# State-space layer: decays made ahead of the scan loop, gate on ScalarE, correction on GpSimd, two tiles between the parts of a step, inputs split in the stage in front

## The edit

The Fourier part's tail and this stage share a new object, ScanFront. The high and low halves of the projection weights are made in the Fourier part's first block; the halves of the inputs, and the dt products, in its tail. In the setup, the decay matrices of all 16 tiles are made: a triangle scaled by dt·A, written for even tiles by GpSimd and for odd ones by ScalarE, a product with the other triangle on TensorE (one of 512 columns in place of four of 128), and the exponential on ScalarE. In the scan block the gate is one Silu on ScalarE in place of a Tanh there and a product on VectorE; the correction and its factor move from VectorE to GpSimd; G is written to two banks, and multiplied with the decay in two halves; the products of a tile come two steps behind its projection and its turning one step; buffers get two to four copies.

```diff
+                if front:
+                    for g in range(G):
+                        front.gpsimd(pool, g)
 
...
 
 
-def l0_ffn(c):
+def l0_ffn(c, front):
...
+                nc.scalar.activation(front.WI[:, 0, :], w("win", 0, 1024), ACT.Copy).then_inc(front.wi_high, 1)
...
+            @block.gpsimd
+            def _(pool):
+                pool.wait_ge(front.wi_high, 1)
+                nc.gpsimd.tensor_tensor(front.WI[:, 1, :], w("win", 0, 1024), front.WI[:, 0, :].bitcast(F32), ALU.subtract)
...
+    def tensor(self, pe, g, base):
+        pe.wait_ge(self.c.nt_ready, base + g + 1)
+        for t in range(GT * g, GT * g + GT):
+            last = self.c.nc.tensor.matmul(self.bank[:, H1 * t:H1 * t + H1], self.c.NT[0][:, P * t:P * t + P],
+                                           self.c.w("win", 1024, H1), start=True, stop=True)
+        last.then_inc(self.dt_made, 1)
...
+    def scalar(self, act, g, base):
+        gs = slice(GW * g, GW * g + GW)
+        act.wait_ge(self.c.nt_ready, base + g + 1)
+        self.c.nc.scalar.activation(self.NS[:, 0, gs], self.c.NT[0][:, gs], ACT.Copy).then_inc(self.ns_high, 1)
+
+    def gpsimd(self, pool, g):
+        gs = slice(GW * g, GW * g + GW)
+        pool.wait_ge(self.ns_high, g + 1)
+        self.c.nc.gpsimd.tensor_tensor(self.NS[:, 1, gs], self.c.NT[0][:, gs], self.NS[:, 0, gs].bitcast(F32), ALU.subtract)
...
+        ED = sb("s_ED", [P, NT_TILES, 512])
...
-                    for t in range(NT_TILES):
-                        last = mm(PS[0][:, H1 * t:H1 * t + H1], NTI[:, P * t:P * t + P], w("win", 1024, H1),
-                                  start=True, stop=True)
-                    last.then_inc(dt_made, 1)
...
+                    pe.wait_ge(mask_ready, 2)
+                    for t in range(NT_TILES):
+                        if t >= 3:
+                            pe.wait_ge(pair_read, t - 2)
+                        mm(up_bank[t % 3][:, :], IDB[:, :], MKB[:, :, :], start=True, stop=False)
+                        pe.wait_ge((up_even, up_odd)[t % 2], t // 2 + 1)
+                        mm(up_bank[t % 3][:, :], w("below"), UP[t % 4][:, :, :], start=False, stop=True).then_inc(pair_made, 1)
...
-                    for g in range(G):
-                        gs = slice(GW * g, GW * g + GW)
-                        nc.scalar.activation(NS[:, 0, gs], NTI[:, gs], ACT.Copy).then_inc(ns_high, 1)
+                    act.wait_ge(dt_ready, 1)
...
+                    def scaled(t):
+                        if t >= 4:
+                            act.wait_ge(pair_made, t - 3)
+                        for h in range(H1):
+                            last = nc.scalar.activation(UP[t % 4][:, h, :], w("upper"), ACT.Copy,
+                                                        scale=DTA[:, H1 * t + h:H1 * t + h + 1])
+                        last.then_inc(up_odd, 1)
+
+                    scaled(1)
...
+                    for t in range(NT_TILES):
+                        if t % 2 == 0 and t + 3 < NT_TILES:
+                            scaled(t + 3)
+                        act.wait_ge(pair_made, t + 1)
+                        nc.scalar.activation(ED[:, t, :], up_bank[t % 3][:, :], ACT.Exp).then_inc(pair_read, 1)
...
                 @block.gpsimd
                 def _(pool):
-                    pool.wait_ge(wi_high, 1)
-                    nc.gpsimd.tensor_tensor(WI[:, 1, :], w("win", 0, 1024), WI[:, 0, :].bitcast(F32), ALU.subtract)\
...
+                    pool.wait_ge(dt_ready, 1)
+                    for t in range(0, NT_TILES, 2):
+                        if t >= 4:
+                            pool.wait_ge(pair_made, t - 3)
+                        nc.gpsimd.tensor_tensor(UP[t % 4][:, :, :], rep(w("upper"), H1),
+                                                DTA[:, H1 * t:H1 * t + H1].unsqueeze(2).to_broadcast([P, H1, P]),
+                                                ALU.mult).then_inc(up_even, 1)
...
+            gbank = (PS[4], PS[5])
...
+            steps = range(NT_TILES + 3)
...
+                        t = i - 2
+                        if live(t):
+                            pe.wait_ge(tb_copied, t + 1)
                             if t:
-                                pe.wait_ge(zx_copied, t)
-                                pe.wait_ge(tz_ready, t)
+                                pe.wait_ge(ge_ready, 2 * t)
+                            for q in range(2):
+                                for r in range(2):
+                                    last = mm(gbank[r][:, P * q:P * q + P], TB[t % 2][64 * r:64 * r + 64, P * q:P * q + P],
+                                              TB[t % 2][64 * r:64 * r + 64, 256 + P * q:256 + P * q + P],
+                                              start=True, stop=True)
+                            last.then_inc(g_made, 1)
...
-                        if 1 <= i <= NT_TILES:
-                            t = i - 1
...
-                                if h == 1:
-
-                                    last.then_inc(g_half, 1)
-                                    pe.wait_ge(g_half, t + 1)
...
-                            mm(db[:, :], IDB[:, :], MKB[:, :, :], start=True, stop=False)
-                            for h in range(H1):
-                                last = mm(db[:, P * h:P * h + P], SL[:, h, :], w("upper"), start=False, stop=h == H1 - 1)
-                            last.then_inc(decay_made, 1)
...
+                        t = i - 2
+                        if live(t):
...
+                            for pair in range(2):
+                                mm(yb[:, 256 + P * pair:256 + P * pair + P],
+                                   rsel(R[t % 3], 0)[:, 2 * pair:2 * pair + 2, :].rearrange("p h n -> p (h n)"),
+                                   XD[t % 3][:, 2 * pair:2 * pair + 2, :].rearrange("p h n -> p (h n)"),
+                                   start=(pair == 0), stop=True, skip_group_check=True)
...
+                            pe.wait_ge(ge_ready, 2 * t + 2)
...
+                                at = 256 * (h % 2) + P * (h // 2)
+                                last = mm(yb[:, 64 * h:64 * h + 64], GE[t % 2][:, at:at + P], XW[t % 3][:, h, :],
...
+                        t = i - 3
+                        if live(t):
...
-                            if t >= 2:
-                                act.wait_ge(yg_ready, t - 1)
-                                act.wait_ge(xw_ready, t - 1)
-                                act.wait_ge(sg_ready, t - 1)
-                            av(ZX[t % 2][:, :], zb[:, :], ACT.Copy).then_inc(zx_copied, 1)
-                            av(TZ[t % 2][:, :], zb[:, 0:256], ACT.Tanh, scale=0.5).then_inc(tz_ready, 1)
...
-                            av(ED[t % 2][:, :], db[:, :], ACT.Exp).then_inc(decay_read, 1)
...
+                                act.wait_ge(xc_ready, t - 2)
+                            av(XR[t % 3][:, :], zb[:, 256:512], ACT.Copy).then_inc(xr_copied, 1)
+                            if t >= 4:
+                                act.wait_ge(yg_ready, t - 3)
+                            av(SG[t % 4][:, :], zb[:, 0:256], ACT.Silu).then_inc(sg_ready, 1)
...
-                            gt(SL[:, :, :], rep(w("below"), H1), DTA[:, hs].unsqueeze(2).to_broadcast([P, H1, P]),
-                               ALU.mult).then_inc(sl_ready, 1)
...
+                        t = i - 1
+                        if live(t):
+                            pool.wait_ge(cc_ready, t + 1)
+                            if t >= 2:
+                                pool.wait_ge(xc_ready, t - 1)
+                            gt(CE[t % 2][:, :], CC[t % 3][:, :], CD[:, H1 * t:H1 * t + H1], ALU.mult).then_inc(ce_ready, 1)
...
+                            gt(XC[t % 3][:, :, :], heads(XR[t % 3]),
+                               CE[t % 2][:, :].unsqueeze(2).to_broadcast([P, H1, 64]), ALU.mult).then_inc(xc_ready, 1)
...
+                        t = i - 2
+                        if live(t):
+                            v.wait_ge(g_made, t + 1)
...
+                            for r in range(2):
+                                tt(GE[t % 2][:, 256 * r:256 * r + 256].rearrange("p (q s) -> p q s", q=2),
+                                   gbank[r][:, 0:256].rearrange("p (q s) -> p q s", q=2),
+                                   ED[:, t, :].rearrange("p (q r s) -> p q r s", q=2, r=2)[:, :, r, :], ALU.mult)\
+                                    .then_inc(ge_ready, 1)
+                        t = i
+                        if live(t):
                             v.wait_ge(proj_made, t + 1)
...
-                        if 1 <= i <= NT_TILES:
-                            t = i - 1
...
-                            tt(GE[:, :], gb[:, :], ED[t % 2][:, :], ALU.mult).then_inc(ge_ready, 1)
-                            xh = ZX[t % 2][:, 256:512].rearrange("p (h n) -> p h n", h=H1)
-                            v.wait_ge(zx_copied, t + 1)
```

(164 more changed lines are left out.)

113 lines of the change are left out of this document (33 added, 80 removed).

## The program it belongs to

```
z, x, B, C, dt = split(norm(h) @ W_in);  dt = softplus(dt + dt_bias);  A = -exp(A_log)
B, C = rope(B, C; angle = cumsum(dt) * freq)
w_s  = trapezoid weight of dt;   H_t = exp(dt_t A) H_(t-1) + w_t B_t x_t^T      (per head)
y_t  = C_t H_t - (C_t . B_t) cd_t x_t
out  = rmsnorm(y * silu(z)) @ W_out
```

## Where the time went without the edit

| | us |
|---|---|
| median of 3 runs | 1049.7 (1044.71 to 1053.59) |
| the profiled execution, its own time | 1047.37 |
| its span in the profile | 1045.5 |
| VectorE busy | 620.0 (59%) |
| TensorE busy | 592.3 (57%) |
| GpSimd busy | 416.4 (40%) |
| ScalarE busy | 376.8 (36%) |

### One profiled run, no edit

One profiled execution on the slowest core, in us unless ns is written; L12 is line 12 of the kernel. 1 busy time (PEld: TensorE's weight loads), 2 busy tenths in 40 slices (PEclk: granted clock), 3 DMA queues, 4 the chain that ended last, 5 costly groups with the idle time before them and its releaser, 6 DMA issues. The chain is left out here.

```text
span 1045.5 us, 12232 instructions
## 1 busy us (share of the span) xinstructions
PE 592.3 (57%) x3375; PEld 481.9 (46%) x3383; DVE 620.0 (59%) x1878; ACT 376.8 (36%) x1017; POOL 416.4 (40%) x448
## 2 busy tenths in 40 slices
PE   1950341788885411757019013849994333699965
PEld 1420341576665311656014012637773232699965
DVE  2589437688885440745577984245997548244433
ACT  3565443233342400535352005441111511355522
POOL 2005231455553323645350103139991311577621
PEclk9985555899998555979559556968996555799986
DMA  5600000000000004978100000000000000899934
GB/s 204 176 1 0 1 1 0 0 1 1 1 1 1 1 18 130 299 251 269 47 1 0 0 0 1 1 0 1 1 0 1 23 18 0 297 331 317 323 115 121
DMA packets 48291, 77.25 MB, mean 74 GB/s; under 512 B 5416, under 2 KB 29488, under 8 KB 48096
## 3 DMA queue, kind: packets, MB, share of 16 engines
q1 hardware_dynamic: 43088, 61.44, 18.3%
q0 software_dynamic: 4848, 10.75, 3.1%
q10 hardware_dynamic: 288, 4.28, 1.0%
HBM read 61.58 MB, written 14.87 MB: 73 GB/s over the span
## 5 line engine op out<-in xcount | busy, mean ns | idle before, releaser
L219 POOL TENSOR_TENSOR RSTD<-VPE,MHALF 128x4 f32<-128x4 f32 x72 | 82.1, 1140 | 293.3 <-DVE VPE L173 247.2
L255 PE MATMUL PS<-W,XNW 128*128 128x128 f32 x128 | 33.1, 410 | 191.1 <-ACT XNW L240 101.9
L255 PEld LDWEIGHTS PS<-W,XNW 128*128 128x128 f32 x128 | 21.8, 208 | 200.4 <-ACT XNW L240 189.9
L1966 DVE SCALAR_TENSOR_TENSOR x_GG<-PS,x_W,x_GE 128x128 f32<-128x128 f32 x156 | 44.0, 345 | 67.7 <-ACT x_GE L1932 67.6
L1888 PE MATMUL PS<-x_XT,x_W 128*128 128x128 f32 x624 | 78.4, 280 | 0.0
L1888 PEld LDWEIGHTS PS<-x_XT,x_W 128*128 128x128 f32 x624 | 75.2, 197 | 0.0
L240 ACT ACTIVATE XNW<-X,NMR,RSTD 128x128 f32<-128x128 f32 x128 | 52.7, 481 | 37.5 <-POOL NMR L221 37.5
L1646 POOL TENSOR_TENSOR h_PR<-h_QK 128x1024 f32<-128x1024 f32 x32 | 61.0, 1927 | 6.6 <-ACT h_QK L1617 6.6
L1586 PE MATMUL PS<-h_PR,W 128*128 128x256 f32 x256 | 62.2, 398 | 1.3 <-POOL h_PR L1646 1.3
L1932 ACT ACTIVATE x_GE<-PS,x_W 128x128 f32<-128x128 f32 x156 | 44.6, 368 | 50.0 <-PE PS L1888 50.0
L1586 PEld LDWEIGHTS PS<-h_PR,W 128*128 128x128 f32 x256 | 48.3, 196 | 15.2 <-POOL h_PR L1646 5.2
(11 more groups left out here) (391 smaller groups left out, 1774.4 us busy)
## 6 DMA issues: line engine op xcount, KB each, us to landing
x_W<-in_l3w SPq DMA_DIRECT2D x39, 512.0 KB, 4.1
m_WE<-in_l1w SPq DMA_DIRECT2D x46, 321.0 KB, 4.1
x_W<-in_l3w SPq DMA_DIRECT2D x39, 260.0 KB, 5.6
W<-in_pack ACTq DMA_DIRECT2D x1, 3603.5 KB
b_rows<-ZERO SPq DMA_DIRECT2D x1, 2967.0 KB, 17.1
m_XB<-b_rows SPq DMA_DIRECT2D x23, 129.0 KB, 4.1
x_YR<-y_rows SPq DMA_DIRECT2D x8, 256.0 KB, 4.8
s_rows<-ZERO SPq DMA_DIRECT2D x1, 1518.0 KB, 7.6
```

The costliest lines, as they stand in the source:

```text
L219: c.nc.gpsimd.tensor_tensor(c.RSTD[:, sl, :], c.VPE[:, sl, :], c.MHALF[:, 0:GT], ALU.pow).then_inc(c.rstd_ready, 1)
L255: last = c.nc.tensor.transpose(bank[:, P * j:P * j + P], c.XN[:, GT * g + j, :], c.w("ident"))
L1966: nc.vector.scalar_tensor_tensor(GG[i % 2][:, k, :], x1_bank[i % 2][:, NSL * k:NSL * k + NSL], W2[i % NB][:, KC * D + k:KC * D + k + 1], G ...
```

## A guess before measuring

VectorE and its ring of handoffs with TensorE were taken to bound the scan loop. From 1049.7 us, minus 37 for sixteen steps, plus 3 filling and 7 for a later sine, it predicted 1023 us, between 1010 and 1040.

## Timing with the edit

New time over old: 0.9639, so faster.

| | before | after |
|---|---|---|
| median, us | 1048.3 (1044.7 to 1053.6, 4 runs) | 1011.2 (1008.0 to 1013.2, 4 runs) |
| ratio, 95% interval | 1 | 0.9639 (0.9587 to 0.9692) |
| profiled execution, its span, us | 1047.37, 1045.5 | 1007.96, 1006.1 |
| setup block begins, us of the span | 148.5 | 155.2 |
| scan block, us of the span | 186.0 to 328.7 | 189.8 to 290.1 |

The median of before is taken over one run more here than in the table ahead. The gain lies in the scan block: 142.7 us before, 100.4 after, 42.3 less; the setup ahead of it ends 3.8 us later.

What follows compares the result with a forecast made beforehand.

Steps and rivals of the forecast that it cites:

- The bound: Scan loop: VectorE and the ring of handoffs it closes with TensorE were said to bound the 8.29 us step.
- the sum: Whole kernel: 1049.7 - 37 for sixteen scan steps + 3 for filling + 7 for the later sine = 1023 us.
- VectorE would keep 5.2 us a step: Scan loop: gate 1.23, correction 0.57 and its product 0.57 leave VectorE's 7.4 us; about 0.15 returns.
- the 0.15 forecast: Scan loop, VectorE: splitting the gate-by-decay product was to give back about 0.15 us a step.
- TensorE would keep 5.5: Scan loop: TensorE, 6.8 us a step, loses the decay products, 1.05 us, and their mask, keeping about 5.5.
- waits going round the engines: Scan loop: product, copy, G, projection and output product still wait across engines, putting the step at 6.0 us.
- one more step of filling: Scan loop: the changed loop needs one more step of filling, put at 3 us once.
- moving the dt products and the splits to the stage in front: Setup: dt matmuls, 6.96 us, leave, but low halves, 4.97, and weights' split, some 2, lengthen the front: about nothing won.
- the sine of the setup starts 5 to 8 us later: Setup, ScalarE: decays near 19 us go into 13.96 us idle, a table load behind them; 7 us in the sum.
- the strongest way to slower: Setup decay products at half clock, 2 us a tile, sine 18 us later, step 7.3 us: 1055 us; slower's chance 0.04.
- 1.23 us of the gate product: Scan loop: moving the gate off VectorE was counted as taking 1.23 us a step from it.
- ScalarE and GpSimd have room: Scan loop: ScalarE, busy 9.44 us of 25, and GpSimd, 13.97, were said to have room.

## Review

### Why the prediction came out as it did

The kernel was forecast at 1023 us in 1010 to 1040, clearly faster; it took 1011.2. The bound and the direction were right. Two terms of the sum were too pessimistic, the step by 9 us and the setup by 3; nothing stood against them, so the time came to lie at the low end of the range.

The main cause of the gain is that VectorE, which bounds the scan loop, is busy 5.25 us a step in place of 7.4. Over the scan block its busy time fell from 116.2 to 83.5 us, and the block from 142.7 to 100.4. Taking VectorE's gate product out of the kernel before, with nothing else moved, brought its step from 8.27 to 7.12 us and the kernel to 1032.4: VectorE's time comes off one for one. With the parts one tile apart again, the changed kernel kept 2.07 of the 2.84 us that a step had lost, and took 1023.5 us. Of the 7.4 us that VectorE was busy in a step before, the change took away the gate product, 1.23, the correction, 0.57, and the product for its factor, 0.57.

- That VectorE would keep 5.2 us a step: right, 5.25. The gate-by-decay product in two halves gave back the 0.15 forecast (0.68 us became 0.84); the product with the gate grew from 0.43 to 0.60 us as well, which the forecast did not have. That TensorE would keep 5.5: it kept 5.0.
- That waits going round the engines would still hold the step at 6.0 us: this step failed. It measured 5.43. With a tile's products one step behind its projection it is 6.20, with VectorE idle 1.15 us; two steps behind, as the change has it, VectorE is idle 0.18 us and busy 97% of the time. The forecast charged the changed loop with waits that its spacing had removed. That is 16 x 0.57 = 9 us of the 12 us between forecast and result.
- That one more step of filling costs 3 us: right. 16 x 2.84 = 45.4 us, and the block gained 42.3. From the last projection to the next block it took 19.8 us, against 19.9 before, though each step had become shorter; with the parts one tile apart it took 15.9.
- That moving the dt products and the splits to the stage in front gains nothing: right. With them back in the setup the kernel took 1009.7 us, against 1011.2, and the runs of the two overlap.
- That the sine of the setup starts 5 to 8 us later, 7 in the sum: this step missed too, it was 3.8 us, and the other 3 us of the difference are here. The chain of decays took 18.4 us (162.2 to 180.6), near the 19 forecast. But the table load of 1.28 us that the forecast put behind it was no new cost: before, it ran at 162.9, ahead of the idle 13.96 us, and now it runs behind the decays. ScalarE was also free for the decays 0.5 us earlier. So the sine moved by 18.4 - 13.96 - 0.5, or about 3.9 us.
- That decay products at the half clock could hold the sine back by 18 us, the strongest way to slower: it did not come. The granted clock was 0.55 at 160 to 165 us, while TensorE was busy 4.78 us of 5, and 1.00 (2.4 GHz) from 165 to 180, and a tile's 512-column product fell from 1.91 us to 1.02. The Trainium skill (TensorE: Matmul & The Clock Gate, Part 1: The HAM clock gate) has the clock go between half and full by how busy TensorE has been. The trace agrees: half at first, full behind a stretch in which TensorE was busy nearly all the time, and half again (0.50) from 186 us on, with TensorE idle since 180.
- That 1.23 us of the gate product is VectorE's work: the number was right for the sum and wrong as a reason. With the gate back on VectorE the changed kernel took 1017.7 us, and the product 0.41 us. In the kernel before, moving the product behind the state's update, where GpSimd waits, cut it from 1.23 to 0.42 us, the step to 7.65, and the kernel to 1041.4 us with all its work kept. So of the gate's 1.23 us about 0.8 came from GpSimd working beside it. The Trainium skill (GPSIMD Engine Reference, Specifications) says that GpSimd shares its SBUF interfaces with VectorE, with contention when VectorE's instruction runs in a 2-port perf mode or has two SBUF inputs. These runs agree for two SBUF inputs, and give the size.
- That ScalarE and GpSimd have room: right, yet the whole gain needs the decays out of the loop too. With them in the loop (and a tanh for a gate, so that no table is switched) TensorE is busy 23.8 us of 25, VectorE waits for it 0.9 us a step, the step is 6.41 us and the kernel takes 1019.1 us.

Put back one at a time, spacing, decays and gate cost 12, 8 and 6.5 us, about 27 of the 37 gained. The move of the correction and of its factor, 1.14 us a step of VectorE's time, was not run alone, nor were the extra buffers and the second bank for G; their shares are not shown.

### What to carry to other kernels

Find the engine that is busy nearly all of a step. Here its time came off one for one, 1.15 us of work for 1.15 us of step. When it has been relieved, look which engine is full next (here TensorE, busy 23.8 us of 25 with the decays in the loop), and move ahead of the loop what that one can do there. Before moving an instruction off VectorE, look at its shortest and median time and at what GpSimd does beside it: one that is three times its shortest may be cured by a new place in the order. Spacing the parts of a step further apart can take away idle time of the bounding engine, which the profile shows beforehand: here the engine was idle 1.15 us a step, and two tiles of distance in place of one brought 0.77.

### What the runs showed of the hardware that was not expected

- A VectorE instruction with two SBUF inputs is stretched by GpSimd beside it: the 128x256 gate product went from 0.42 to 1.23 us, a 128x256 product of the rotated values from 0.42 to 0.87, and a 128x4 product took 0.57 in every tile (its length alone was not seen). A 128x256 instruction with an input in PSUM kept 0.41 to 0.42 us.
- A one-input instruction is stretched as well. In the setup, beside GpSimd's triangles, a 128x2048 one took 1.95 us and each two-input one of the same size 3.07 us; where the decays were in the loop and GpSimd idle, they took 1.23 and 2.29. GpSimd pays too, up to 2.84 us for what takes 1.04 alone. Rows of VectorE by line, changed kernel and the one with the decays in the loop:

```profile
L698 DVE SCALAR_TENSOR_TENSOR s_ANG<-s_TURN,s_ANG 128x2048 f32<-128x2048 f32 x3 | 9.2, 3068 | 0.1
...
L695 DVE TENSOR_SCALAR s_TURN<-s_ANG 128x2048 f32<-128x2048 f32 x1 | 1.9, 1946 | 0.0
```

```profile
L662 DVE SCALAR_TENSOR_TENSOR s_ANG<-s_TURN,s_ANG 128x2048 f32<-128x2048 f32 x3 | 6.9, 2292 | 0.1
```

The last one-input instruction of this kind in the setup ran with GpSimd idle in the changed kernel, and beside GpSimd's low halves when the splits were back in the setup; ScalarE made the last decay beside it both times. It took 1.23 us and 2.17:

```profile
179.71 1.23 DVE L700 TENSOR_SCALAR s_ANG<-s_ANG 128x2048 f32<-128x2048 f32 x1
```

```profile
177.68 7.99 POOL L671 TENSOR_TENSOR s_NS<-NT,s_NS 128x512 fp32r<-128x512 f32 x4
...
179.90 2.17 DVE L709 TENSOR_SCALAR s_ANG<-s_ANG 128x2048 f32<-128x2048 f32 x1
```

- The clock won in the setup was lost again: TensorE had no work from 180 to 189.7 us, and from 189.7 to 194, under the first projection of the scan, the granted clock was 0.50 (1.2 GHz).
